# Graph attention over adjacency masks: GpSimd's per-pair work moved to VectorE and ScalarE

### Which function is being tuned?

```python
feats = (X @ W).reshape(-1, H, D)
a_self  = einsum('nhd,hd->nh', feats, att_self)
a_neigh = einsum('nhd,hd->nh', feats, att_neigh)
scores = leaky_relu(a_self.T[:, :, None] + a_neigh.T[:, None, :], 0.2)
scores = scores + (-1e10 * (1.0 - A))[None, :, :]
out = einsum('hij,jhd->ihd', softmax(scores), feats) + bias
```

### What was edited?

GpSimd's loop over the pairs goes. VectorE takes the multiplications, copies, subtractions and the whole of `combine`, in parts placed between the steps of the mask loop; `combine` handles both heads of a pair in one instruction each. The three casts to bf16 of each `prepare` for a later pair go to ScalarE, ahead of the masks of steps 18, 24 and 30. VectorE's share of the masks falls from 26 to 25 of 64.

```diff
-DVE_SHARE = 26, 64
+DVE_SHARE = 25, 64
...
+        def combine(eng, chain, pr, part):
+            a = fac[:, 0, :, bass.ds(pr * 2, 2)].rearrange("p t e -> p e t")
+            c = fac[:, 2, :, bass.ds(pr * 2, 2)].rearrange("p t e -> p e t")
+            mb, md = r_h[:, :, :, 0:D + 1], r_h[:, :, :, D + 1:C]
+            if part == 0:
+                chain(eng.tensor_tensor(md, s_d[:, :, :, :].rearrange("p t e c -> p e t c"), md, ALU.subtract))
+            if part == 1:
+                chain(eng.tensor_tensor(mb, mb, a.unsqueeze(3).to_broadcast([P, 2, T, D + 1]), ALU.mult))
+            if part == 2:
+                chain.wait()
+                chain(eng.tensor_tensor(md, md, c.unsqueeze(3).to_broadcast([P, 2, T, D + 1]), ALU.mult))
+            if part == 3:
+                chain.wait()
+                chain(eng.tensor_tensor(feat[...], mb[:, :, :, 0:D], md[:, :, :, 0:D], ALU.add))
+                chain(eng.tensor_tensor(den[...], mb[:, :, :, D], md[:, :, :, D], ALU.add))
+                chain.wait()
...
         @block.gpsimd
-            with pool.Fori(0, PAIRS - 1) as pr:
-                pool.wait_ge(g_loaded, pr + 1)
-                prepare(nc.gpsimd, chain, pr + 1, g_next).then_inc(g_made, 1)
-                pool.wait_ge(sums_ready, pr + 1)
-                combine(nc.gpsimd, chain, pr)
-                pool.sem_inc(sums_used, 1)
...
         (ScalarE)
+            def cast_next(pr, q):
+                act.wait_ge(g_left, 6 * pr + 4 + q)
+                ins = nc.scalar.activation(g_next[:, :, :, q, :], g_val[:, :, :, :], ACT.Copy)
+                ins.then_inc(g_cast if q < 2 else g_made, 1)
+
+                    for k in range(e * T, (e + 1) * T):
+                        if casts and k in (18, 24, 30):
+                            cast_next(pr, (k - 18) // 6)
...
         (VectorE)
-                    if k == 7:
-                        dve.wait_ge(sums_used, pr + 1)
+                    if also is not None:
+                        also(k)
...
+            def make_next(pr, k):
+                if k == 14:
+                    (the two multiplications and two copies of prepare, for pair pr + 1, each counting up g_left)
+                if k in (21, 27):
+                    q = (k - 21) // 6
+                    dve.wait_ge(g_cast, 2 * pr + q + 1)
+                    v.tensor_tensor(g_val[:, :, :, :], g_val[:, :, :, :], g_next[:, :, :, q, :], ALU.subtract).then_inc(g_left, 1)
+
+            def combine_last(pr, k):
+                if k in (4, 5, 6, 8):
+                    combine(v, chain, pr, (4, 5, 6, 8).index(k))
...
-            steps(0, 0, 4, done=())
+            steps(0, 0, 12, done=())
             with dve.Fori(0, PAIRS - 1) as pr:
-                steps(pr, 4, STEPS + 1)
+                steps(pr, 12, STEPS + 1, also=lambda k: make_next(pr, k))
                 begin(pr + 1)
                 steps(pr + 1, 0, 2)
                 evac_sd(pr, HALF - 1)
                 steps(pr + 1, 2, 4)
                 finish_tail(pr)
+                steps(pr + 1, 4, 12, also=lambda k: combine_last(pr, k))
-            steps(PAIRS - 1, 4, 8)
...
-            steps(PAIRS - 1, 8, STEPS + 1)
+            steps(PAIRS - 1, 12, STEPS + 1)
...
-            combine(v, chain, PAIRS - 1)
+            for part in range(4):
+                combine(v, chain, PAIRS - 1, part)
```

More of the change, by code:

```diff
@@ L227, in graph_layers @@
         g_loaded = sem("g_loaded")
-        sums_ready = sem("sums_ready")
-        sums_used = sem("sums_used")
+        g_left = sem("g_left")
+        g_cast = sem("g_cast")
         x1_back = sem("x1_back")
@@ L319, in buffer_free @@
             return STEPS * pr + user + 1 + RING
[L321 to L352, removed]
+        def prepare(eng, chain, pr, dst, part):
+            if part == 0:
+                fh = feat[:, :, bass.ds(pr * 2 * D, 2 * D)].rearrange("p t (e d) -> p t e d", e=2)
+                for m, o in ((1, 0), (3, D + 1)):
+                    fm = fac[:, m, :, bass.ds(pr * 2, 2)]
+                    chain(eng.tensor_tensor(g_val[:, :, :, o:o + D], fh, fm.unsqueeze(3).to_broadcast([P, T, 2, D]), ALU.mult))
+                    chain(eng.tensor_copy(g_val[:, :, :, o + D], fm))
+            if part >= 1:
+                chain.wait()
+            if part in (1, 3):
+                chain(eng.tensor_copy(dst[:, :, :, part // 2, :], g_val[:, :, :, :]))
+            if part in (2, 4):
+                chain(eng.tensor_tensor(g_val[:, :, :, :], g_val[:, :, :, :], dst[:, :, :, part // 2 - 1, :], ALU.subtract))
+            if part == 5:
+                return eng.tensor_copy(dst[:, :, :, 2, :], g_val[:, :, :, :])
@@ new lines, in combine @@
+        def combine(eng, chain, pr, part):
+            a = fac[:, 0, :, bass.ds(pr * 2, 2)].rearrange("p t e -> p e t")
+            c = fac[:, 2, :, bass.ds(pr * 2, 2)].rearrange("p t e -> p e t")
+            mb, md = r_h[:, :, :, 0:D + 1], r_h[:, :, :, D + 1:C]
+            if part == 0:
+                chain(eng.tensor_tensor(md, s_d[:, :, :, :].rearrange("p t e c -> p e t c"), md, ALU.subtract))
[6 more added lines that the diff above has]
+                chain.wait()
+                chain(eng.tensor_tensor(feat[:, :, bass.ds(pr * 2 * D, 2 * D)].rearrange("p t (e d) -> p e t d", e=2),
+                                        mb[:, :, :, 0:D], md[:, :, :, 0:D], ALU.add))
+                chain(eng.tensor_tensor(den[:, :, bass.ds(pr * 2, 2)].rearrange("p t e -> p e t"), mb[:, :, :, D], md[:, :, :, D], ALU.add))
+                chain.wait()
@@ L459, in _ @@
             nc.gpsimd.partition_all_reduce(nmax[:, 1, :], nmax[:, 0, :], P, RMAX).then_inc(nmax_ready, 1)
-            pool.wait_ge(exp_out, 2)
-            with pool.Fori(0, PAIRS - 1) as pr:
-                chain.body(pr, 8 + 10)
-                pool.wait_ge(g_loaded, pr + 1)
-                prepare(nc.gpsimd, chain, pr + 1, g_next).then_inc(g_made, 1)
-                pool.wait_ge(sums_ready, pr + 1)
-                combine(nc.gpsimd, chain, pr)
-                pool.sem_inc(sums_used, 1)
-                chain.end(PAIRS - 1)
             pool.wait_ge(g_loaded, PAIRS)
@@ L571, in _, with pair_masks @@
             na = sum(not on_dve(k) for k in range(STEPS))
-            with act.Fori(0, PAIRS) as pr:
-                chain.body(pr, 1)
+            def cast_next(pr, q):
+                act.wait_ge(g_left, 6 * pr + 4 + q)
+                ins = nc.scalar.activation(g_next[:, :, :, q, :], g_val[:, :, :, :], ACT.Copy)
+                ins.then_inc(g_cast if q < 2 else g_made, 1)
+            def pair_masks(pr, casts):
                 chain.do(nc.scalar.activation(k_cur, n_cols[:, 1, bass.ds(2 * pr, 2), :].rearrange("p h t -> p (h t)"), ACT.Copy))
-                chain.end(PAIRS)
                 for e in range(2):
                     act.wait_ge(row_loaded[e], row_of(pr, e))
-                    mine = [k for k in range(e * T, (e + 1) * T) if not on_dve(k)]
-                    for k in mine:
+                    for k in range(e * T, (e + 1) * T):
+                        if casts and k in (18, 24, 30):
+                            cast_next(pr, (k - 18) // 6)
+                        if on_dve(k):
+                            continue
                         act.wait_ge(mask_free, buffer_free(pr, k))
@@ L586, in _ @@
                     act.sem_inc(row_free[e], 1)
+            with act.Fori(0, PAIRS - 1) as pr:
+                chain.body(pr, 1)
+                pair_masks(pr, True)
+                chain.end(PAIRS - 1)
+            pair_masks(PAIRS - 1, False)
             def copy_xt(j):
@@ L992, in finish_tail @@
                 dve.wait_ge(sd_free, HALF * pr + HALF + 2)
-                dve.sem_inc(sums_ready, 1)
             def finish_head(pr, e):
@@ L1008, in begin, with steps @@
                 v.tensor_copy(aux[:, 0:T * C3].bitcast(BF16), aux[:, T * C3:2 * T * C3].bitcast(BF16)).then_inc(g_loaded, 1)
-            def steps(pr, k0, k1, done=(first,)):
+            def steps(pr, k0, k1, done=(first,), also=None):
                 for k in range(k0, k1):
@@ L1030, in _ @@
             dve.wait_ge(exp_out, 1)
-            prepare(v, chain, 0, g).then_inc(g_loaded, 1)
+            for part in range(5):
+                prepare(v, chain, 0, g, part)
+            prepare(v, chain, 0, g, 5).then_inc(g_loaded, 1)
             dve.wait_ge(cols_ready, 1)
-            steps(0, 0, 4, done=())
+            dve.wait_ge(exp_out, 2)
+            def make_next(pr, k):
+                if k == 14:
+                    fh = feat[:, :, bass.ds((pr + 1) * 2 * D, 2 * D)].rearrange("p t (e d) -> p t e d", e=2)
+                    for m, o in ((1, 0), (3, D + 1)):
+                        fm = fac[:, m, :, bass.ds((pr + 1) * 2, 2)]
+                        v.tensor_tensor(g_val[:, :, :, o:o + D], fh, fm.unsqueeze(3).to_broadcast([P, T, 2, D]), ALU.mult).then_inc(g_left, 1)
+                        v.tensor_copy(g_val[:, :, :, o + D], fm).then_inc(g_left, 1)
+                if k in (21, 27):
```

(10 more changed lines are left out.)

### What does the profiler show before the change?

How to read it: one execution, slowest core, us unless ns; L and a number is a source line. 1 busy time by engine, 2 the same in 40 slices (tenths; PEclk the granted TensorE clock), 3 DMA queues, 4 the chain that set the end, 5 groups by cost and what they waited for, 6 DMA issues and landing times.

```text
span 1178.0 us, 38845 instructions
## 1 busy us (share of the span) xinstructions
PE 839.6 (71%) x16892; PEld 765.4 (65%) x16892; DVE 1040.3 (88%) x1096; ACT 939.5 (80%) x497; POOL 187.8 (16%) x327
## 2 busy tenths in 40 slices
PE   3777775467666656765666755766559999999996
PEld 3766774357565656755666754766548788787884
DVE  5999997699999999998999999999877676778897
ACT  4777774589999779998599986999548677887885
POOL 0444441060000730004700026000000000000000
PEclk8788887668998788897698887879859999999998
DMA  8999990500101001002001010010000000000001
GB/s 280 386 419 405 416 410 18 173 3 3 74 4 74 3 2 73 3 3 74 2 9 68 3 75 3 3 43 3 2 1 1 1 1 1 2 1 1 1 5 32
DMA packets 21858, 90.58 MB, mean 77 GB/s; under 512 B 11232, under 2 KB 11488, under 8 KB 12512
## 3 DMA queue, kind: packets, MB, share of 16 engines
q1 hardware_dynamic: 20832, 88.35, 19.4%
q10 hardware_dynamic: 896, 0.20, 0.1%
HBM read 86.31 MB, written 2.23 MB: 75 GB/s over the span
## 4 chain that ended last, share of the span: by engine, by line
issue 36%; PE 23%; DVE 22%; DMA 9%; POOL 8%; ACT 1%; ACTq 0%; POOLq 0%; DVEq 0%; SPq 0%
PE bank L769 17%; DMA big<-in_adj_dram 9%; DVE big L975 4%; DVE big L854 3%; DVE ring L1061 3%; DVE low L984 2%; DVE big L984 2%; PE bank L783 2%; POOL low L342 1%; DVE low L975 1%; POOL low L330 1%; PE bank L780 1%; POOL low L332 1%; POOL low L327 1%; POOL low L326 1%
## 5 line engine op out<-in xcount | busy, mean ns | idle before, releaser
L583 ACT ACTIVATE big<-big,low 128x4096 fp8e4<-128x4096 f32 x152 | 551.1, 3697 | 59.4 <-PE bank L732 56.0
L732 PE MATMUL bank<-low,big 128*128 128x54 bf16 x6656 | 233.2, 195 | 226.1 <-DVE big L975 214.7
L732 PEld LDWEIGHTS bank<-low,big 128*128 128x128 fp8e4 x6656 | 214.1, 102 | 237.0 <-issue 236.9
L975 DVE TENSOR_TENSOR big<-big,adj 128x1024 int32<-128x1024 int32 x208 | 272.4, 1332 | 1.7 <-ACT big L583 1.7
L769 PE MATMUL bank<-ring,rhs 128*128 128x512 f32 x1024 | 249.6, 399 | 7.9 <-DVE ring L1061 6.9
L599 ACT ACTIVATE ring<-adj 128x2048 fp32r<-128x2048 fp8e4 x112 | 209.6, 1910 | 41.0 <-PE bank L769 40.8
L769 PEld LDWEIGHTS bank<-ring,rhs 128*128 128x128 f32 x1024 | 190.8, 190 | 53.8 <-DVE ring L1061 13.4
L1061 DVE CAST ring<-adj 128x2048 fp32r<-128x2048 fp8e4 x144 | 174.0, 1223 | 40.2 <-PE bank L769 39.4
L740 PE MATMUL bank<-low,adj 128*128 128x54 bf16 x4096 | 172.6, 198 | 0.0
L692 PE MATMUL bank<-low,big 128*128 128x64 bf16 x3072 | 116.9, 208 | 54.0 <-POOL low L451 54.0
L854 DVE TENSOR_SCALAR_CACHE_REDUCE big<-big 128x2048 uint8<-128x2048 f32 x64 | 145.8, 2279 | 8.5 <-issue 5.2
(11 more groups left out here) (144 smaller groups left out, 542.1 us busy)
## 6 DMA issues: line engine op xcount, KB each, us to landing
big<-in_adj_dram SPq DMA_DIRECT2D x64, 1024.0 KB, 7.0
big<-scratch_rows SPq DMA_DIRECT2D x7, 2048.0 KB, 7.4
big<-scratch_rows SPq DMA_DIRECT2D x4, 512.0 KB, 4.3
feat<-in_x_dram SPq DMA_DIRECT2D x2, 512.0 KB, 5.5
scratch_x<-big SPq DMA_DIRECT2D x4, 256.0 KB, 3.3
big<-scratch_x SPq DMA_DIRECT2D x1, 1024.0 KB, 5.0
out_dram<-feat SPq DMA_DIRECT2D x8, 128.0 KB, 2.0
scratch_rows<-big SPq DMA_DIRECT2D x8, 16.0 KB
```

Of the source, the lines that this page charges most:

```text
L583: nc.scalar.activation(mask[k % RING].bitcast(FP8), s_row[e], ACT.Sigmoid, bias=k_cur[:, k:k + 1], scale=STEP, saturate=False).then_inc(cm ...
L732: last = nc.tensor.matmul(bank[SUM_BANKS[e][it // PER_BANK]][:, c0:c0 + C3], m8[:, it * P:(it + 1) * P], g[:, jt, e, :, :].rearrange("p q ...
L975: v.tensor_tensor(m32, m32, a32, ALU.bitwise_and).then_inc(mask_ready, 1)
```

### How fast was the old version?

| What | us |
|---|---|
| median of 3 runs | 1175.03 (1170.51 to 1176.98) |
| the profiled execution's own time / its span | 1179.73 / 1178.0 |
| VectorE busy over the span | 1040.3 (88%) |
| ScalarE busy | 939.5 (80%) |
| TensorE busy | 839.6 (71%) |
| GpSimd busy | 187.8 (16%) |
| one pair, from one start of GpSimd's `combine` to the next (387.27 to 543.95) | 156.68 |
| in it: VectorE / ScalarE / GpSimd / TensorE busy | 151.4 / 138.3 / 34.8 / 102.0 |
| the last pair's `combine` on VectorE (850.48 to 853.96) | 3.5 |

### Did it help?

Faster: a run takes 2.3% less time than it did.

The changed kernel takes 1149.43 us (median, 1147.33 to 1150.34) against 1175.38 us before: a ratio of 0.9767, 95% interval 0.9742 to 0.9792, or 26 us less.

A forecast was written before the change was run, and what follows sets the result against it. VectorE was taken to set the attention stage's pace: 40 - 22 + 9 = 27 us less, of which ScalarE's limit and the cast chain leave 20 us, giving 1155 us, between 1146 and 1167 us.

The forecast's parts named there:

- The contention and GpSimd's signal cost VectorE some 40 us: Attention stage: ands and compares slower during GpSimd's bursts, 13 us with the wait, three times, some 40 us of VectorE's time.
- The change pays for it with 22 us on VectorE: Multiplies, small copies and subtractions, about 4 us a pair, and a merged combine of about 3.3 us: 22 us for three pairs.
- One compare fewer in four pairs returns 9 us: Attention stage: VectorE does one compare fewer in each of four pairs, which returns 9 us.
- Outside GpSimd's bursts VectorE is never idle: Attention stage: VectorE sets the pace, with an and at 1.23 us and a compare at 2.35 us in undisturbed rows.
- ScalarE limits that: a pair needs at least 148 us, and 7 of the 27 us are lost to the cast chain: Attention stage: 39 masks and three casts need at least 148 us a pair against 156.7 us; 20 us off, not 27.
- The way to a slower time, casts and subtractions stalling each other by 8 us a pair: Attention stage: both engines stall 8 us per pair beyond the balance, giving about 1183 us; chance of slower 0.05.

The follow-up runs named there:

- the shorter bursts of memsets: The changed kernel with unneeded GpSimd bursts of memsets of 1152 elements, 8 in place of 16 where prepare was: 1152.13 us, ratio 0.9773 to the kernel before.

### Why was the prediction right, and where its sum was off?

The main cause, shown by experiment: GpSimd's work in the pair loop slowed VectorE's own instructions, and VectorE set the pace of the stage. These instructions are the compares, which write VectorE's share of the masks, and the ands of every mask with the adjacency. Adding GpSimd bursts of the old kind to the changed kernel, with nobody using their results, raised it from 1149.4 to 1181.7 us; leaving GpSimd's loop work out of the kernel before lowered that from 1177.3 to 1139.1 us. With the work moved but the old split of the masks kept (26 of 64 for VectorE), the kernel took 1157.0 us where the kernel before took 1177.8. The new split (25) is the smaller part: alone it gave 9 us in the kernel before, and taken back in the changed kernel it cost 7.5 us.

Point by point:

- *The contention and GpSimd's signal cost VectorE some 40 us.* Right. Over the stage the ands went from 336.0 to 312.6 us, 23.4 us less at the same number; the compares from 256.8 for 104 to 234.4 for 100, of which four compares at 2.34 us account for 9.4 and the contention for 13.0. With 6.0 us of waits for GpSimd in three pairs (the longest 2.1) that is 42 us.
- *The change pays for it with 22 us on VectorE.* Right. After, the stage has 8.1 us of subtractions, 4.1 us of multiplications, about 1 us of small copies and some 9.6 us for three combines, 23 us.
- *One compare fewer in four pairs returns 9 us.* Right, 9.4 us. VectorE's sum is then 42 - 23 + 9 = 28 us; the profiled spans differ by 30 us and the medians by 26 us.
- *Outside GpSimd's bursts VectorE is never idle.* Not quite. Over the stage before, VectorE idled 19.7 us; 6.0 of them were for GpSimd, and its longest other waits were for TensorE's sums (8.5 us). After, it idles 11.0 us. So 2.7 us of other idle time went too, which the sum of 28 us leaves out.
- *ScalarE limits that: a pair needs at least 148 us, and 7 of the 27 us are lost to the cast chain.* This is the step that was mis-sized: four masks more at 3.70 us and nine casts at 1.2 us were to add 26 us to ScalarE's busy time, and the stage shows 22 us more (555.8 to 577.5). The middle pairs take 145.8 and 145.9 us, less than what was called the least possible. The 3.70 us of a mask is the length of its record and not its distance to the next: the records of neighbours overlap. The row that it was taken from says so itself, with 551.1 busy us for 152 masks, 3.63 us each. The timeline of the changed kernel shows it:

```profile
398.34 7.29 ACT L581 ACTIVATE big<-big,low 128x4096 fp8e4<-128x4096 f32 x2
405.54 3.69 ACT L581 ACTIVATE low<-big,low 128x4096 fp8e4<-128x4096 f32 x1
...
413.27 1.15 ACT L567 ACTIVATE low<-low 128x1152 bf16<-128x1152 f32 x1
414.32 3.69 ACT L581 ACTIVATE big<-big,low 128x4096 fp8e4<-128x4096 f32 x1
```

  where two masks take 7.20 us from start to start and a cast 1.05. So 39 masks and three casts need 140.4 + 3.2 us; the change of pair and of row and a wait of 0.4 us for a buffer make up the rest of the 145.8. The cast chain took nothing: no cast waited for VectorE and no subtraction for a cast. Hence 1149.4 us, 5.6 us below the forecast of 1155 and within its range of 1146 to 1167.
- *The way to a slower time, casts and subtractions stalling each other by 8 us a pair.* It did not come: in front of the nine casts and the six subtractions the rows show 0.0 us of idle.

The mask a pair that ScalarE took over made room on VectorE: with the old split in the changed kernel VectorE had 146.6 busy us in a pair of 147.7, and ScalarE waited 24.7 us for buffers. The steps from before to after are 1177 (before), 1139 (GpSimd's loop work left out), 1157 (the work back, on VectorE and ScalarE, old split) and 1149 us (new split).

The mechanism agrees with what the Trainium skill states in "SBUF — State Buffer", section "Who interferes with whom": VectorE and GpSimd share a pair of SBUF ports, a VectorE instruction with two SBUF inputs contends with a GpSimd instruction that reads SBUF and not with one that only writes it, and the lock on the shared pair is exclusive. The traces agree for the ands, which have two inputs: in the bursts that read, they took 1.70 us on average in the kernel before (12 of them between 545 and 590 us) and 1.97 us where the bursts were added back, instead of 1.22; beside the shorter bursts of memsets alone (531 to 569 us of that run) they kept 1.21 us, and of the two only the compares grew (2.41 us on average over the stage against 2.34). That a port is what they share is the page's account; the runs show which pairs of instructions collide.

### What carries over to other kernels?

Work given to an engine off the critical path is not free when its instructions lengthen those of the engine that sets the pace: compare the mean of the same instruction in and out of the other engine's bursts, and multiply. Here 23 us of work on the busiest engine was cheaper than some 40 us of hindrance. When the last slack of a second engine is spent, take its need from start to start in the timeline (3.60 us for a mask here), not from the durations of the rows (3.70), which overlap.

### What was not expected of the hardware?

A GpSimd memset and a compare of VectorE hold each other up whole. In the changed kernel with GpSimd bursts of 16 and 12 memsets added, which nobody needs, a memset takes 1.10 us, or 2.85 to 3.31 us if it starts during a compare, with nothing in between. First the memsets, then VectorE (start us, duration us):

```profile
543.36 1.10 POOL L476 MEMSET low<- 128x1152 f32 x1 [0.15 <-POOL low L476]
544.62 1.10 POOL L476 MEMSET low<- 128x1152 f32 x1 [0.15 <-POOL low L476]
545.86 3.21 POOL L476 MEMSET low<- 128x1152 f32 x1 [0.15 <-POOL low L476]
...
557.42 1.10 POOL L476 MEMSET low<- 128x1152 f32 x1 [0.15 <-POOL low L476]
```

```profile
545.70 2.34 DVE L1014 TENSOR_SCALAR big<-big,low 128x4096 uint8<-128x4096 f32 x1
547.96 1.21 DVE L1005 TENSOR_TENSOR big<-big,adj 128x1024 int32<-128x1024 int32 x1
...
557.35 3.32 DVE L1014 TENSOR_SCALAR big<-big,low 128x4096 uint8<-128x4096 f32 x1
```

The memset of 545.86 us ends 1.11 us after VectorE's next instruction starts (547.96), so it runs in full once the compare is through. The other way round a compare loses at most about one memset: that of 557.35 us takes 3.32 us against 2.34. The memset beside it starts 0.07 us later and still takes its 1.10 us: of memsets that start within 0.1 us of a compare's start, some go first and some are held up.
